# Expert weights fetched with a shrinking lead, and the stores of expert outputs moved from SP's queue to ACT's

## The chip, the cores and the metric

The kernel runs on one core of a Trainium2 chip. The metric is the device time of one execution in microseconds. The kernel before takes 445.03 us, the median of three runs (443.68 to 447.48).

## The reference

`x` has 4096 rows of 128 numbers, `adj` is a 4096 x 4096 matrix. Everything is float32.

```python
x = x + adj @ (layernorm(x) @ W.T + b)                 # the graph layer
z = layernorm(x)
logits = z @ Wr + br                                    # 64 experts
top, idx = top_k(logits, 2); gates = softmax(top)
for e in range(64):                                     # the experts, 128 -> 256 -> 128
    y = relu(z @ W1[e] + b1[e]) @ W2[e] + b2[e]
    out = out + combine[:, e:e+1] * y                   # combine holds the two gates of each row
x = x + out
```

Each row goes to two of the 64 experts, so 8192 row copies have to be worked on.

## The kernel before

**Graph layer and routing.** Up to about 230 us the kernel streams the adjacency matrix through SBUF and TensorE multiplies it with the normalised rows, in chunks of 512 rows. Each chunk is then normalised, its experts are chosen, and each row copy gets a slot such that the copies of one expert lie together. POOL writes the rows to these slots in DRAM (`dispatched_rows`).

**Expert blocks.** The slots make 128 blocks of 128 rows (`BLOCKS`), and all rows of a block have the same expert. In order, for each block n: TensorE transposes its rows (L805), VectorE copies them to SBUF (L644), TensorE makes the first layer (L812), ScalarE (ACT) applies relu in two instructions (L403), TensorE makes the second layer (L822), and VectorE copies the result into a ring of 16 places in `z_sb` (L666). TensorE works interleaved: transpose of n+2, first layer of n+1, second layer of n. `y_done` counts finished second layers, `y_ready` counts finished copies. The 128 blocks are four turns of 32 (`TURN`); the first and the last are written out, the two in the middle are one loop.

**Weights.** A block needs 128 x 514 numbers of weights, 257 KB. There are 32 homes for them, so the weights of block n go where those of n - 32 lay. SP issues them in order (L292). The first 32 are loaded without a wait on blocks; from block 32 on SP waits until `y_done` is n - 31. Every eight blocks SP loads eight expert numbers into registers first (L285).

**Rows in and out.** Rows come from `dispatched_rows` four blocks at a time, issued by ACT three such loads ahead, at blocks 3, 7, 11 and so on (L385). Results go four blocks at a time to `expert_rows` in DRAM; SP issues them (L277), each behind the weights of the fourth block of a group: the store of blocks 4q to 4q+3 stands behind the fetch for block 4q+35.

**Gathers and sums.** For each of the 32 tiles of 128 original rows, POOL gathers the two results of each row from `expert_rows` (L335, two gathers a tile). The gathers of tile t wait until blocks up to 66 + 2t, rounded up to four, are stored. The slots are such that no row of tile t lies further on. VectorE multiplies and adds them (L676), for tiles 0 to 19 between the last blocks and for the rest after them, and SP stores `out` four tiles at a time (L271), in the last turn between the stores of y.

Of the kernel before, what the change touches and what calls it, by code (L numbers as in the profile page):

```python
# [17 lines left out]
P = 128  # L18
# [16 lines left out]
GROUP = 4  # L35
BLOCKS = (N * K + E * (P - 1)) // P + 1
TURN = 32
YRING = 16
RINGS = TURN // YRING
QUAD = 4  # L40
QUADS = YRING // QUAD
# [6 lines left out]
TURNS = BLOCKS // TURN  # L48
# [11 lines left out]
SUM_AT = [max(BLOCKS - TURN + 1 + t, 80 + 5 * t // 2) for t in range(TILES)]  # L60
# [2 lines left out]


STORES = [(c * TPC, TPC) for c in range(OUTS - 1)] + [(TILES - TAIL - TAIL, TAIL), (TILES - TAIL, 1), (TILES - 1, 1)]
STORE_AFTER = {SUM_AT[t + n - 1] // QUAD: (t, n) for t, n in STORES if SUM_AT[t + n - 1] < BLOCKS}
assert BLOCKS == 128 and BLOCKS % TURN == 0 and TURNS == LATE


def gnn_moe(nc, x, adj_t, adj_tail, w_t, w_last, b, w_router, b_router, w_experts, b2, consts, out):  # L70
# [5 lines left out]
    y_dram = nc.dram_tensor("expert_rows", [ROWS, D], F32)  # L76

    with ExitStack() as ctx:
# [91 lines left out]
        y_sb = z_sb  # L170
# [5 lines left out]
        in_adj, in_zeros, in_h = adj_half // WCOLS, 16 * D // WCOLS, (TILES - YRING) * D // WCOLS  # L176
# [39 lines left out]
        y_done, y_ready = sem("y_done"), sem("y_ready")  # L216
        y_out = [sem(f"y_out{s}") for s in range(QUADS)]
# [5 lines left out]
        @block.sync  # L223
        def _(sp):
            xv = x.rearrange("(t p) d -> p t d", p=P)
            for g in range(TILES // GROUP):
                sp.dma_start(x_sb[:, g * GROUP:(g + 1) * GROUP, :], xv[:, g * GROUP:(g + 1) * GROUP, :]).then_inc(x_in[g], 16)
                sp.dma_start(adj_sb[:, g, :, :], adj_t[0, :, g * CPS:(g + 1) * CPS, :]).then_inc(adj_in[g], 16)
            sp.dma_start(cst[:, :], consts).then_inc(consts_in, 16)
            sp.dma_start(wt[:, :], w_t).then_inc(gnn_w_in, 16)  # L230
            sp.dma_start(last_bc[:, :], w_last.rearrange("(o d) -> o d", o=1).to_broadcast([P, D])).then_inc(gnn_w_in, 16)

            sp.dma_start(proj[D - 1:D, :], b.rearrange("(o d) -> o d", o=1)).then_inc(gnn_w_in, 16)
            sp.dma_start(wr[:, :], w_router).then_inc(router_w_in, 16)
            sp.dma_start(br_bc[:, :], b_router.rearrange("(o d) -> o d", o=1).to_broadcast([P, E])).then_inc(router_w_in, 16)
            sp.wait_ge(b2_zeroed, 1)
            for half in range(2):
                sp.dma_start(b2_sb[half * E:(half + 1) * E, half, :], b2).then_inc(router_w_in, 16)
            rows_z = rows_dram.ap().rearrange("(z p r) c -> z p (r c)", p=P, r=16)

            def load_chunk(j, zero_part):
                for s in range(SLOTS):
                    sp.wait_ge(adj_used, (j - 1) * SLOTS + s + 1)
                    sp.dma_start(adj_sb[:, s, :, :], adj_t[bass.ds(j, 1), :, s * CPS:(s + 1) * CPS, :].rearrange(
                        "o p c n -> p (o c) n")).then_inc(adj_in[s], 16)
                    if zero_part is not None and s % 2 == 1 and s < 7:
                        z = zero_part * 3 + s // 2
                        if z < rows_z.shape[0]:
                            if z == 0:
                                sp.wait_ge(zeros_set, 1)  # L250

                            sp.dma_start(rows_z[z], zeros[:, :]).then_inc(rows_zeroed, 16)

            for j in range(1, 4):
                load_chunk(j, j - 1)
            with sp.Fori(4, WHOLE) as j:
                load_chunk(j, None)
            for c in range(2):
                for h in range(SLOTS // 2):
                    s = c * SLOTS // 2 + h  # L260
                    sp.wait_ge(adj_used, (WHOLE - 1) * SLOTS + s + 1)
                    sp.dma_start(tail_sb[:, s, :, :], adj_tail[c, :, h * 2 * CPS:(h + 1) * 2 * CPS, :]).then_inc(adj_in[s], 16)


            ov = out.rearrange("(t p) d -> p t d", p=P)
            yv = y_dram.ap().rearrange("(l p u) c -> l p u c", u=QUAD, p=P)

            def store(t, tiles):
                ts = slice(t, t + tiles)
                sp.wait_ge(f_step, K * (t + tiles))  # L270
                sp.dma_start(ov[:, ts, :], x_sb[:, ts, :]).then_inc(stored, 16)  # L271

            def store_y(i, q):

                load = RINGS * QUADS * i + q
                sp.wait_ge(y_ready, QUAD * (load + 1))
                sp.dma_start(yv[bass.ds(load, 1), :, :, :].rearrange("o p u c -> p (o u) c"),  # L277
                             y_sb[:, q % QUADS * QUAD:(q % QUADS + 1) * QUAD, :]).then_inc(y_out[q % QUADS], 16)


            def load_turn(i):
                for m in range(TURN):
                    n = TURN * i + m
                    if m % LOOKUP == 0:
                        _, experts = nc.values_load_multi_w_load_instructions(  # L285
                            expert_row[0:1, bass.ds(n, LOOKUP)], engines=[mybir.EngineType.SP], min_val=0, max_val=E - 1,
                            skip_runtime_bounds_check_because="VectorE compares them with E as it makes them")
                    if isinstance(n, int) and n == TURN - in_h:
                        sp.wait_ge(adj_used, SLOTS * (WHOLE + 1))
                    if not isinstance(n, int) or n >= TURN:  # L290
                        sp.wait_ge(y_done, n - TURN + 1)
                    sp.dma_start(weights(m, 0, WCOLS), w_experts[bass.ds(experts[m % LOOKUP], 1), :, :].rearrange(  # L292
                        "o p c -> p (o c)")).then_inc(wb_in[m], 16)
                    if m % QUAD == QUAD - 1 and (not isinstance(n, int) or n >= TURN):
                        store_y(i - 1, m // QUAD)

            sp.wait_ge(experts_known, 1)
            sp.wait_ge(rows_zeroed, 16 * 8)
            sp.wait_ge(adj_used, SLOTS * WHOLE + SLOTS // 2)
            load_turn(0)  # L300
            sp.wait_ge(experts_known, 2)
            with sp.Fori(1, TURNS - 1) as i:
                load_turn(i)
            load_turn(TURNS - 1)
            for q in range(TURN // QUAD):
                store_y(TURNS - 1, q)
                if (BLOCKS - TURN) // QUAD + q in STORE_AFTER:
                    store(*STORE_AFTER[(BLOCKS - TURN) // QUAD + q])
            for t, tiles in STORES[len(STORE_AFTER):]:
                store(t, tiles)  # L310
            sp.wait_ge(stored, 16 * len(STORES))

# [27 lines left out]
        def _(act):  # L340
# [43 lines left out]
            def load_rows(load, slot):  # L384
                act.dma_start(xb[:, slot, :, :], rows_v[bass.ds(load, 1), :, :, :].rearrange(  # L385
                    "o p u c -> p (o u) c")).then_inc(xb_in[slot], 16)

            def relu_turn(i, last):
                for m in range(TURN):
                    n = TURN * i + m  # L390

                    q = m // QUAD
                    if m % QUAD == 3 and (not last or q + AHEAD < RINGS * QUADS):
                        load = RINGS * QUADS * i + q + AHEAD
                        if not isinstance(load, int) or load >= QUADS:
                            act.wait_ge(xbt_done, QUAD * (load - QUADS + 1))
                        load_rows(load, (q + AHEAD) % QUADS)
                    act.wait_ge(wb_in[m], 16 * (i + 1))
                    act.wait_ge(hid_done, n + 1)
                    if not isinstance(n, int) or n >= 2:  # L400
                        act.wait_ge(y_done, n - 1)
                    for f in range(HID // P):
                        last_f = act.activation(  # L403
                            hid_t[:, m % 2, f, :], bank[2 + m % 2][:, f * P:(f + 1) * P], ACT.Relu,
                            bias=weights(m, WCOLS - HID // P + f, WCOLS - HID // P + f + 1))
                    last_f.then_inc(hid_ready, 1)
                    if m == BIAS_AT[2]:
                        act.wait_ge(combt_done, PAIRS + i + 1)
                        act.wait_ge(bias_done, PAIRS + i)
                        act.copy(combine_t[:, 0:CHUNK // 2], combt_ps[:, 0:CHUNK // 2]).then_inc(combt_copied, 1)  # L410
# [5 lines left out]
            with act.Fori(1, TURNS - 1) as i:  # L416
                relu_turn(i, False)
            relu_turn(TURNS - 1, True)

        @block.vector  # L420
        def _(dve):
# [472 lines left out]
```

## Time and profile before

| | us |
|---|---|
| median of three runs | 445.03 |
| the profiled execution | 445.74 |
| its span, first to last instruction | 443.9 |
| first copy of an expert output to the last (L666) | 280.6 to 414.0 |
| first gather of expert rows to the last (L335) | 358.6 to 437.4 |

| engine | busy us | share of the span |
|---|---|---|
| TensorE, matmul | 392.4 | 88% |
| TensorE, weight load | 271.9 | 61% |
| VectorE | 238.5 | 54% |
| ACT | 131.7 | 30% |
| POOL | 125.7 | 28% |

The shares are means over stages that have different limits: the adjacency stage to about 230 us, the end of the routing to about 277, the blocks to 414, and the gathers to the end. The 40 slices of the page are 11.1 us each. The chain of waits is followed back from the last instruction and tells which engine the end depended on in each stretch.

### The profile page before, as it was taken

Reading aid. Unit: us, or ns where it says so; the run is one execution under the profiler, and the core shown is the slowest. Engines: PE = TensorE matmul, PEld = TensorE weight load, DVE = VectorE, ACT = ScalarE, POOL = GpSimd, SP = SyncE. Lnnn points to the kernel's source line nnn. Section 1 sums busy time; section 2 is a strip of 40 time slices with the busy share of each in tenths; the row PEclk is TensorE's granted clock in tenths of the full one; section 3 lists DMA queues with packets and bytes.
Section 4 is the critical chain, followed back from the end, with each engine's and each line's share of the span. In section 5 each row is a group of like instructions: output and inputs, shape, how many; then the busy total and the mean of one; then the engine's idle time right before and its main releaser. Section 6 shows DMA issues by size and latency. Waiting matters only on the chain.

```text
span 443.9 us, 7672 instructions
## 1 busy us (share of the span) xinstructions
PE 392.4 (88%) x2048; PEld 271.9 (61%) x2048; DVE 238.5 (54%) x1110; ACT 131.7 (30%) x338; POOL 125.7 (28%) x134
## 2 busy tenths in 40 slices
PE   3999999999999999999999755999999999999200
PEld 1444544545545444454687633999999999999200
DVE  5862364373472663633867865454554554786422
ACT  1011201312012112011122220556656656656100
POOL 2000000006742060150335313000000057777773
PEclk9999999999999999999999956899999999999755
DMA  8999999999998788897812992599999999976432
GB/s 317 402 395 425 429 425 426 427 427 425 425 375 310 278 317 289 283 325 285 288 50 61 390 379 96 179 346 367 365 391 390 384 386 386 400 237 194 123 96 60
DMA packets 51500, 139.30 MB, mean 314 GB/s; under 512 B 6929, under 2 KB 15634, under 8 KB 42258
## 3 DMA queue, kind: packets, MB, share of 16 engines
q1 hardware_dynamic: 42770, 122.21, 72.9%
q0 software_dynamic: 4096, 8.40, 6.1%
q10 hardware_dynamic: 4608, 8.39, 5.2%
q8 instruction: 11, 0.18, 0.2%
q14 instruction: 15, 0.12, 0.1%
HBM read 115.90 MB, written 23.07 MB: 313 GB/s over the span
## 4 chain that ended last, share of the span: by engine, by line
PE 80%; DVE 9%; POOL 4%; issue 3%; DMA 2%; POOLq 0%; ACT 0%; SPq 0%; DVEq 0%
PE acc L694 37%; PE bank L812 12%; PE bank L822 12%; PE acc L702 7%; POOL adj_sb L335 4%; PE bank L805 3%; PE acc L777 3%; PE bank L723 2%; PE bank L711 2%; DMA adj_sb<-adj_t 1%; PE acc L737 1%; PE bank L717 1%; DVE x_sb L622 1%; PE bank L731 1%; DVE x_sb L676 1%
## 5 line engine op out<-in xcount | busy, mean ns | idle before, releaser
L694 PE MATMUL acc<-adj_sb,z_sb 128*128 128x512 f32 x384 | 169.7, 594 | 0.0
L325 POOL DMA_INDIRECT dispatched_rows<-rows_sb,slot_of x64 | 62.9, 983 | 206.5 <-DMA dispatched_rows<-zeros 98.5
L694 PEld LDWEIGHTS acc<-adj_sb,z_sb 128*128 128x128 f32 x384 | 71.1, 190 | 80.4 <-issue 80.4
L335 POOL DMA_INDIRECT adj_sb<-expert_rows,slot_of x64 | 60.5, 946 | 105.6 <-DMA expert_rows<-z_sb 89.8
L666 DVE COPY z_sb<-bank 128x128 f32<-128x128 f32 x128 | 37.2, 291 | 54.7 <-PE bank L822 54.6
L403 ACT ACTIVATE hid_t<-bank,adj_sb 128x128 f32<-128x128 f32 x120 | 37.6, 364 | 23.7 <-PE bank L812 23.4
L644 DVE COPY xb_t<-bank 128x128 f32<-128x128 f32 x128 | 36.0, 282 | 4.3 <-PE bank L805 3.7
L822 PE MATMUL bank<-adj_sb,hid_t 128*128 128x128 f32 x240 | 37.0, 276 | 0.0
L812 PE MATMUL bank<-xb_t,adj_sb 128*128 128x128 f32 x240 | 36.8, 276 | 0.1
L805 PE MATMUL bank<-cst,xb 128*128 128x128 f32 x128 | 35.2, 277 | 1.0 <-DMA xb<-dispatched_rows 1.0
L403 ACT ACTIVATE hid_t<-bank,wb 128x128 f32<-128x128 f32 x88 | 27.6, 364 | 28.1 <-PE bank L812 27.7
L702 PE MATMUL acc<-adj_sb,z_sb 128*128 128x512 f32 x64 | 29.4, 623 | 7.3 <-DMA adj_sb<-adj_t 7.3
L676 DVE SCALAR_TENSOR_TENSOR x_sb<-adj_sb,gates,x_sb 128x128 f32<-128x128 f32 x64 | 22.4, 350 | 18.7 <-DMA adj_sb<-expert_rows,slot_of 17.6
L812 PEld LDWEIGHTS bank<-xb_t,adj_sb 128*128 128x128 f32 x240 | 31.5, 191 | 0.7 <-issue 0.6
L520 DVE TENSOR_TENSOR logits<-bank,br_bc 128x256 f32<-128x256 f32 (+1 forms) x9 | 3.6, 395 | 52.5 <-PE bank L723 52.5
L822 PEld LDWEIGHTS bank<-adj_sb,hid_t 128*128 128x128 f32 x240 | 31.5, 191 | 0.0
L357 ACT COPY agg_t<-acc 128x512 f32<-128x512 f32 (+1 forms) x9 | 4.8, 539 | 87.1 <-PE acc L694 68.6
L777 PE MATMUL acc<-adj_sb,z_sb 128*128 128x256 f32 x128 | 29.6, 382 | 0.0
L812 PE MATMUL bank<-xb_t,wb 128*128 128x128 f32 x176 | 28.0, 283 | 0.3 <-DVE xb_t L644 0.3
L822 PE MATMUL bank<-wb,hid_t 128*128 128x128 f32 x176 | 27.7, 281 | 0.0
L702 PEld LDWEIGHTS acc<-adj_sb,z_sb 128*128 128x128 f32 x64 | 12.7, 201 | 23.2 <-issue 14.2
L777 PEld LDWEIGHTS acc<-adj_sb,z_sb 128*128 128x128 f32 x128 | 23.6, 190 | 3.5 <-issue 0.7
(123 smaller groups left out, 444.1 us busy)
## 6 DMA issues: line engine op xcount, KB each, us to landing
adj_sb<-adj_t SPq DMA_DIRECT2D x56, 1024.0 KB, 12.0
adj_sb<-w_experts SPq DMA_DIRECT2D x60, 257.0 KB, 5.5
wb<-w_experts SPq DMA_DIRECT2D x44, 257.0 KB, 5.2
dispatched_rows<-zeros SPq DMA_DIRECT2D x8, 1024.0 KB, 20.3
adj_sb<-adj_tail SPq DMA_DIRECT2D x8, 1024.0 KB, 4.8
xb<-dispatched_rows ACTq DMA_DIRECT2D x32, 256.0 KB, 5.7
expert_rows<-z_sb SPq DMA_DIRECT2D x32, 256.0 KB, 5.5
zeros<-w_experts SPq DMA_DIRECT2D x12, 257.0 KB, 6.4
```

Source lines behind the costliest of these rows:

```text
L325: pool.indirect_dma_start(out=rows_dram[:, :], out_offset=bass.IndirectOffsetOnAxis(ap=slot_of[:, k, t:t + 1], axis=0), in_=rows_sb[:, t, ...
L335: pool.indirect_dma_start(out=pairs_sb[:, k, t, :], out_offset=None, in_=y_dram[0:written * QUAD * P, :], in_offset=bass.IndirectOffsetOnA ...
L403: last_f = act.activation(hid_t[:, m % 2, f, :], bank[2 + m % 2][:, f * P:(f + 1) * P], ACT.Relu, bias=weights(m, WCOLS - HID // P + f, WC ...
L644: dve.tensor_copy(xb_t[:, m % 2, :], bank[m % 2][:, 0:P]).then_inc(xbt_copied, 1)
L666: dve.tensor_copy(y_sb[:, y, :], bank[4 + m % 2][:, 0:D]).then_inc(y_ready, 1)
L676: dve.scalar_tensor_tensor(x_sb[:, t, :], pairs_sb[:, k, t, :], gates[:, k, t:t + 1], x_sb[:, t, :], ALU.mult, ALU.add).then_inc(f_step, 1)
L694: last = pe.matmul(bank_acc[:, :], z_sb[:, c, :], adj_sb[:, s, i, :], start=(c == 0), stop=(c == TILES - 1))
L702: last = pe.matmul(acc[0][:, :], z_sb[:, c, :], adj_sb[:, c // CPS, c % CPS, :], start=(c == 0), stop=(c == TILES - 1))
L777: last = pe.matmul(acc[j % 2][:, 0:TAIL * P], z_sb[:, t, :], tail_sb[:, s, t % (2 * CPS), :], start=(t == 0), stop=(t == TILES - 1))
L805: pe.transpose(bank[m % 2][:, 0:P], xb[:, q, m % QUAD, 0:D], ident).then_inc(xbt_done, 1)
L812: last = pe.matmul(bank[2 + m % 2][:, f * P:(f + 1) * P], weights(m, f * P, (f + 1) * P), xb_t[:, m % 2, :], start=True, stop=True)
L822: last = pe.matmul(bank[4 + m % 2][:, 0:D], hid_t[:, m % 2, f, :], weights(m, HID + f * D, HID + (f + 1) * D), start=(f == 0), stop=(f == ...
```

## The change

Three things change. SP's wait before a fetch of weights is `min(1 + 3 * (n - TURN) // 2, n - LEAD)` with a LEAD of 10 in place of `n - TURN + 1`: the lead over `y_done` is 31 blocks at block 32 and falls to 10 at block 74, where it stays. SP's loop over the two middle turns is written out. The stores of y rows are issued by ACT, behind the relus of blocks 5, 9, 13 and so on, and the last one behind all blocks; the stores of `out` stand together at the end of SP's program.

```diff
+LEAD = 10
...
-            def store_y(i, q):
-
-                load = RINGS * QUADS * i + q
-                sp.wait_ge(y_ready, QUAD * (load + 1))
-                sp.dma_start(yv[bass.ds(load, 1), :, :, :].rearrange("o p u c -> p (o u) c"),
-                             y_sb[:, q % QUADS * QUAD:(q % QUADS + 1) * QUAD, :]).then_inc(y_out[q % QUADS], 16)
...
-                    if not isinstance(n, int) or n >= TURN:
-                        sp.wait_ge(y_done, n - TURN + 1)
+                    if n >= TURN:
+                        sp.wait_ge(y_done, min(1 + 3 * (n - TURN) // 2, n - LEAD))
                     sp.dma_start(weights(m, 0, WCOLS), w_experts[bass.ds(experts[m % LOOKUP], 1), :, :].rearrange(
                         "o p c -> p (o c)")).then_inc(wb_in[m], 16)
-                    if m % QUAD == QUAD - 1 and (not isinstance(n, int) or n >= TURN):
-                        store_y(i - 1, m // QUAD)
...
-            with sp.Fori(1, TURNS - 1) as i:
+            for i in range(1, TURNS):
                 load_turn(i)
-            load_turn(TURNS - 1)
-            for q in range(TURN // QUAD):
-                store_y(TURNS - 1, q)
-                if (BLOCKS - TURN) // QUAD + q in STORE_AFTER:
-                    store(*STORE_AFTER[(BLOCKS - TURN) // QUAD + q])
-            for t, tiles in STORES[len(STORE_AFTER):]:
+            for t, tiles in STORES:
                 store(t, tiles)
...
+            def store_y(load, q):
+
+                act.wait_ge(y_ready, QUAD * (load + 1))
+                act.dma_start(yv[bass.ds(load, 1), :, :, :].rearrange("o p u c -> p (o u) c"),
+                              y_sb[:, q * QUAD:(q + 1) * QUAD, :]).then_inc(y_out[q], 16)
...
                     last_f.then_inc(hid_ready, 1)
+                    if m % QUAD == 1 and (m >= QUAD or not isinstance(i, int) or i >= 1):
+                        store_y(RINGS * QUADS * i + m // QUAD - 1, (m // QUAD - 1) % QUADS)
...
             relu_turn(TURNS - 1, True)
+            store_y(BLOCKS // QUAD - 1, QUADS - 1)
```

SP's program at the end of the last turn. The last fetches of weights (into `zeros` and `z_sb`) and what stands behind them; before:

```order
L292 DMA z_sb<-w_experts 128x514
L277 DMA expert_rows<-z_sb 128x512 [waits y_ready] x3
L271 DMA out<-x_sb 128x4x128 [waits f_step]
L277 DMA expert_rows<-z_sb 128x512 [waits y_ready]
L271 DMA out<-x_sb 128x4x128 [waits f_step]
L277 DMA expert_rows<-z_sb 128x512 [waits y_ready]
L271 DMA out<-x_sb 128x4x128 [waits f_step]
```

and now:

```order
L282 DMA zeros<-w_experts 128x514
L282 ISA [waits y_done]
L282 DMA z_sb<-w_experts 128x514
L282 ISA [waits y_done]
L282 DMA z_sb<-w_experts 128x514
L269 DMA out<-x_sb 128x4x128 [waits f_step] x7
```

No store of y rows is left in SP's program, and the stores of `out` stand behind the last fetch.

ACT's program in the last third of the first turn, from block 23 on (its homes in `adj_sb`, then `zeros`; the number behind wb_in is the block); before:

```order
L385 DMA xb<-dispatched_rows 128x512 [waits xbt_done]
L403 ACTIVATE hid_t<-bank,adj_sb 128x128 [waits y_done,hid_done,wb_in23]
L403 ACTIVATE hid_t<-bank,adj_sb 128x128
L403 ACTIVATE hid_t<-bank,adj_sb 128x128 [waits y_done,hid_done,wb_in24]
L403 ACTIVATE hid_t<-bank,adj_sb 128x128
L403 ACTIVATE hid_t<-bank,adj_sb 128x128 [waits y_done,hid_done,wb_in25]
L403 ACTIVATE hid_t<-bank,adj_sb 128x128
L403 ACTIVATE hid_t<-bank,zeros 128x128 [waits y_done,hid_done,wb_in26]
```

and now:

```order
L368 DMA xb<-dispatched_rows 128x512 [waits xbt_done]
L394 ACTIVATE hid_t<-bank,adj_sb 128x128 [waits y_done,hid_done,wb_in23]
L394 ACTIVATE hid_t<-bank,adj_sb 128x128
L394 ACTIVATE hid_t<-bank,adj_sb 128x128 [waits y_done,hid_done,wb_in24]
L394 ACTIVATE hid_t<-bank,adj_sb 128x128
L394 ACTIVATE hid_t<-bank,adj_sb 128x128 [waits y_done,hid_done,wb_in25]
L394 ACTIVATE hid_t<-bank,adj_sb 128x128
L376 DMA expert_rows<-z_sb 128x512 [waits y_ready]
L394 ACTIVATE hid_t<-bank,zeros 128x128 [waits y_done,hid_done,wb_in26]
```

The store of blocks 20 to 23 stands between the relus of blocks 25 and 26, and waits for the copy of block 23.

## Rows read from the trace of the kernel before

**Rows 1.** The page: the span, and the DMA engines' busy tenths in 40 slices.
```profile
span 443.9 us, 7672 instructions
...
DMA  8999999999998788897812992599999999976432
```

**Rows 2.** Chain that ended last, from 406 us on: start us, us, what.
```profile
406.31 2.32 DMA expert_rows<-z_sb
408.69 0.94 POOL adj_sb L335
...
437.41 2.50 DMA adj_sb<-expert_rows,slot_of
```

**Rows 3.** Timeline of POOL, first and last gather: start us, us, what, [idle before].
```profile
358.61 0.97 POOL L335 DMA_INDIRECT adj_sb<-expert_rows,slot_of  x1 [86.40 <-DMA expert_rows<-z_sb]
...
437.41 0.94 POOL L335 DMA_INDIRECT adj_sb<-expert_rows,slot_of  x1 [0.30 <-issue]
```

**Rows 4.** Line L666, copies of y: duration ns min/median/max, first and last start.
```profile
L666 DVE COPY z_sb<-bank x128: 278/292/293, 280.6 to 414.0; 128x128 f32<-128x128 f32 x128
```

**Rows 5.** Timeline from 350 to 353 us, around the store of blocks 64 to 67.
```profile
350.77 0.29 DVE L666 COPY z_sb<-bank 128x128 f32<-128x128 f32 x1 [0.51 <-PE bank L822]
...
351.28 0.46 SPq L277 DMA_DIRECT2D expert_rows<-z_sb  x1
...
351.54 0.62 ACT L403 ACTIVATE hid_t<-bank,wb 128x128 f32<-128x128 f32 x2 [0.59 <-PE bank L812]
...
352.24 0.53 PEld L822 LDWEIGHTS bank<-wb,hid_t 128*128 128x128 f32 x4
...
352.55 0.37 ACT L403 ACTIVATE hid_t<-bank,wb 128x128 f32<-128x128 f32 x1
...
352.77 0.34 ACTq L385 DMA_DIRECT2D xb<-dispatched_rows  x1
```

**Rows 6.** The page's DMA issues: queue, count, KB each, median us to landing.
```profile
wb<-w_experts SPq DMA_DIRECT2D x44, 257.0 KB, 5.2
xb<-dispatched_rows ACTq DMA_DIRECT2D x32, 256.0 KB, 5.7
expert_rows<-z_sb SPq DMA_DIRECT2D x32, 256.0 KB, 5.5
```

**Rows 7.** Windows: stretch, length, busy us (count) by engine, PEclk, DMA share, GB/s.
```profile
280.00:286.00 6.00, 6.00 (x54) 6.00 (x54) 2.89 (x12) 3.65 (x13) 0.00 (x0) 0.97 0.71 213
...
340.00:346.00 6.00, 6.00 (x57) 6.00 (x56) 2.99 (x13) 3.75 (x12) 0.00 (x0) 1.00 1.05 381
...
370.00:376.00 6.00, 6.00 (x56) 6.00 (x56) 2.92 (x13) 3.75 (x13) 4.63 (x5) 1.00 1.04 398
...
388.00:394.00 6.00, 6.00 (x52) 5.85 (x52) 5.38 (x21) 3.20 (x11) 4.47 (x6) 1.00 0.84 270
```

**Rows 8.** Line L277, landings of y stores issued in 288:290, 354:356, 376:378, 394:396.
```profile
DMA to landing us min/median/max: 4.1/4.1/4.1
...
DMA to landing us min/median/max: 6.1/6.1/6.1
...
DMA to landing us min/median/max: 8.9/8.9/8.9
...
DMA to landing us min/median/max: 2.4/2.4/2.4
```

**Rows 9.** Timeline of SP's queue: the next two stores of y rows.
```profile
355.51 0.43 SPq L277 DMA_DIRECT2D expert_rows<-z_sb  x1
...
360.38 0.42 SPq L277 DMA_DIRECT2D expert_rows<-z_sb  x1
```

**Rows 10.** Landings in 364:380: weights (line L292), then x loads (line L385).
```profile
DMA to landing us min/median/max: 5.6/8.5/9.8
...
DMA to landing us min/median/max: 5.7/5.7/5.7
```

**Rows 11.** Line L285, SP's loads of expert numbers: duration ns min/median/max.
```profile
L285 SPq TENSOR_LOAD <-expert_row x16: 521/551/1164, 240.4 to 372.9; - x16
```

More of the change, by code:

```diff
@@ L65 @@
 STORES = [(c * TPC, TPC) for c in range(OUTS - 1)] + [(TILES - TAIL - TAIL, TAIL), (TILES - TAIL, 1), (TILES - 1, 1)]
-STORE_AFTER = {SUM_AT[t + n - 1] // QUAD: (t, n) for t, n in STORES if SUM_AT[t + n - 1] < BLOCKS}
 assert BLOCKS == 128 and BLOCKS % TURN == 0 and TURNS == LATE
@@ L265, in _ @@
             ov = out.rearrange("(t p) d -> p t d", p=P)
-            yv = y_dram.ap().rearrange("(l p u) c -> l p u c", u=QUAD, p=P)
             def store(t, tiles):
@@ L287, in load_turn @@
                             skip_runtime_bounds_check_because="VectorE compares them with E as it makes them")
-                    if isinstance(n, int) and n == TURN - in_h:
+                    if n == TURN - in_h:
                         sp.wait_ge(adj_used, SLOTS * (WHOLE + 1))
-                    if not isinstance(n, int) or n >= TURN:
-                        sp.wait_ge(y_done, n - TURN + 1)
+                    if n >= TURN:
+                        sp.wait_ge(y_done, min(1 + 3 * (n - TURN) // 2, n - LEAD))
                     sp.dma_start(weights(m, 0, WCOLS), w_experts[bass.ds(experts[m % LOOKUP], 1), :, :].rearrange(
                         "o p c -> p (o c)")).then_inc(wb_in[m], 16)
-                    if m % QUAD == QUAD - 1 and (not isinstance(n, int) or n >= TURN):
-                        store_y(i - 1, m // QUAD)
             sp.wait_ge(experts_known, 1)
@@ L386, in load_rows @@
                     "o p u c -> p (o u) c")).then_inc(xb_in[slot], 16)
+            yv = y_dram.ap().rearrange("(l p u) c -> l p u c", u=QUAD, p=P)
+            def store_y(load, q):
+                act.wait_ge(y_ready, QUAD * (load + 1))
+                act.dma_start(yv[bass.ds(load, 1), :, :, :].rearrange("o p u c -> p (o u) c"),
+                              y_sb[:, q * QUAD:(q + 1) * QUAD, :]).then_inc(y_out[q], 16)
             def relu_turn(i, last):
```

## The prediction

> **What bounds the kernel now.** I read the page first: the span is 443.9 us, and the 16 DMA engines are at nine tenths or more from about slice 27 to slice 35 [rows 1]. The chain of waits then says which of the busy engines sets the end [rows 2]: it leaves the expert blocks with a store of y rows at 406.31 and is POOL from 408.69 on. The last gather starts at 437.41, and 6.5 us later (a landing of 2.50, two additions, the last store of out) the span is over. So TensorE is not the end, although it is busy until 414.
>
> The timeline of POOL shows how far back this chain really goes [rows 3]. POOL is idle for 86.40 us until a store of y rows lands, starts its first gather at 358.61 and its 64th at 437.41. That is (437.41 - 358.61) / 63 = 1.25 us for each, the 0.94 of a gather and a pause of 0.3. The gathers stand back to back for 79 us. **The end is the start of the first gather plus about 85 us.** Four blocks give work for four gathers (5.0 us); TensorE makes four blocks in about 4.2 us, since the copies of y of blocks 0 and 67 start at 280.6 and 350.77, 1.05 us apart on average [rows 4, 5]. POOL therefore falls behind the blocks, and what TensorE does after block 67 matters only if it loses more than POOL is behind.
>
> The first gather reads blocks 0 to 67. The copy of block 67 starts at 350.77 and SP issues its store at 351.28 [rows 5]; the gather starts at 358.61. These 7.33 us are one landing (I leave about 0.3 us of it to POOL's own pause before a gather). It is long because the DMA engines are full: a block needs 257 KB of weights and 64 KB each of x rows and y rows (a quarter of a 256 KB transfer) [rows 6], 0.394 MB, at 1.05 us a block 376 GB/s. The windows read 381 GB/s at a share of 1.05 in 340 to 346 [rows 7]. The median landing of the 32 y stores is 5.5 us, and the one at 355.51 took 6.1, against 2.4 us at 394, where no weights are loaded [rows 6, 8].
>
> **The change, part by part.**
>
> *The weights of blocks 32 to 73.* Before, block n is fetched when n - 31 outputs are done. Now the wait is min(1 + 3(n - 32)//2, n - 10): one fetch per 1.5 blocks until y_done is 64, and then one per block, ten behind. The demand up to block 64 falls to 2/3 x 0.263 + 0.131 = 0.307 MB per block, 293 GB/s, or 0.77 of the 381 measured when full. After block 64 (about 347 us) it is 376 GB/s again, just under 381. So the queue is nearly empty when block 67 is stored, and no longer some 5 us deep.
>
> *The y stores, from SP to ACT.* All 32 move. ACT issues the store of blocks 4q to 4q+3 behind both relus of block 4q+5; before, SP issued it as soon as the copy was there. The ACT rows show what that costs [rows 5]. The relu of block 69 starts at 351.54. The load of x rows that the program has behind a relu pair starts 0.22 us after the first relu of that pair (352.55, 352.77), so the store comes at about 351.8, **0.5 us later than SP did it**. The copy it waits for ended at 351.06, so the wait is empty. Its issue takes about 0.34 us. I take the cost for TensorE at zero: the x load of the same length is hidden, because the second relu is queued ahead of it and of a block of 1.01 us (351.54 to 352.55) the relu pair takes 0.62, so ACT has 0.39 us left. If that cover is gone, each store costs up to 0.34 + 0.08 (register work) = 0.42 us.
>
> *The stores of out* leave the places between the y stores on SP. They now stand behind the last fetch of weights (y_done 117, about 403 us instead of 380). The first ones are some 14 us late, the last ones wait for POOL as before: nothing at the end. *The unrolled loop on SP* removes register work and a branch from an engine that waits anyway: nothing.
>
> *The sum.* Let L be the landing of the store that decides. The first gather starts at 351.8 + L + 0.3; it started at 358.61, so the gain is 6.5 - L. The store of the next four blocks and the one after must not be later than POOL: they are issued 4.23 and 9.10 us behind the first [rows 5, 9] while POOL wants them after 5.0 and 10.0, which lets them land 0.8 and 0.9 us slower. L has two ends. From below it is the 2.4 us of the store at 394, at a share of about 0.84 or less [rows 7, 8]. From above it is the 6.1 us of the store at 355.51, with nothing relieved [rows 8]. The nearest row is the store at 288, just after the share was 0.71 and as it rises: 4.1 us [rows 7, 8]. At block 67 the engines have been at some 0.77 for 60 us and at 0.98 for 4 us, so I take 3.5 for the first store and 4.7 for the third, whose 0.9 is given: **L = 3.8, a gain of 2.7 us**, with ends at 0.4 and 4.1.
>
> x rows and y rows now share ACT's queue, apart from the weights. In the stretch from 364 to 380, where gathers ran beside the weights, weights on SP's queue landed after 8.5 us in the median and y stores on it after up to 8.9, but the x loads on ACT's queue after 5.7 [rows 8, 10]. That speaks for the move. The Trainium skill, DMA: Bandwidth & Descriptors, section "Issuing engines are not separate DMA queues", speaks against it: transfers from any engine run on the same 16 DMA engines, and another issuer saves only the time of issuing. By that rule the move itself gives nothing and only the thinner weights do. If this rule were all, and the engines filled up again by block 67, it would be the second rival below.
>
> The profiled execution took 445.74 us, 0.7 above the median of 445.03. 445.74 - 2.7 = 443.0 on its scale, 442.3 on that of the median.
>
> **What is late next.** The weights after block 73. A block's weights are wanted nine blocks after they are asked for, 9.1 us, less up to 0.6 us where SP first loads eight expert numbers (0.55 us) [rows 11]. With gathers beside them the DMA engines carried 398 GB/s, of which the gathers take 52 (a gather moves 128 rows of 512 bytes, 65.5 KB, in 1.25 us) [rows 3, 7]. About 345 are left for a demand of 376. Before, landings grew to at most 9.8 us at 380, about 22 us after the gathers began [rows 10]; growing from 3.5 instead of some 6.5, they reach 9 us near 400, where the last weights are fetched. TensorE may lose a few us in the last 25 blocks. This is hidden: the last copy of y started at 414.0 and was done at 414.3 [rows 4], its store landed some 2.3 us later (the landing at 406.31 [rows 2]), at 416.6, and the first of the four gathers that need it started at 437.41 - 3 x 1.25 = 433.66, 17 us later. Of that 14 are left when POOL starts 2.7 earlier.
>
> **Rivals.**
>
> *Faster still* (10 in 100): the store lands in 2.0 to 2.4 us and POOL never waits. Gain 4.1 to 4.5, about 440.7. For it: 2.4 was read at 394. Against it: there no weights were fetched at all, and here they are, at full rate from block 64 on.
>
> *No relief* (8 in 100): the y store lands in about 6 us although it has its own queue. Gain 0.4, 444.6. For it: the demand is back at 376 of 381 some 4 us before the store that counts. Against it: a queue needs time to fill.
>
> *Slower: ACT holds up TensorE* (8 in 100). If the issue on ACT delays the next relu, the next second layer starts late. 17 stores lie before the first gather. At 0.42 us each that is 7.1 us, less 2.7: 4.4 slower, 449.4. It decides from 2.7 / 17 = 0.16 us a store. For it: the relu pair of 351.54 ends at 352.16, and TensorE begins to load the hidden rows that it writes at 352.24 [rows 5]; there is little room. Against it: the x loads are issued in the same place at the same length, and the next relu is not late.
>
> *The lead of ten is too short* (4 in 100). It decides when TensorE ends over 14 us later. 53 blocks from 75 on at 1.01 + 14 / 53 = 1.28 us are 308 GB/s for weights, x and y. At 290 GB/s it is 1.36 us, 4 us beyond the slack, 446.5. Against it: about 345 were measured.
>
> **The numbers.** The forecast has 70 in 100, so the time is 442.3, with 440.5 to 444.6 as its own range. The range for 8 in 10 goes to 439.8, past the faster rival, and to 446.6, which takes in the spread of the runs, a weak form of the ACT delay and the short lead. About 1% (4.45 us) is what a measurement of this kernel can tell from no change. Faster by more: the faster rival at its end and a little of the forecast, 13. Slower by more: the stronger half of the ACT rival, half of the lead, and some spread, 10. Within 1%: 77.
>
> **What would show it.** The first gather at about 355.9 and still 64 of them 1.25 us apart; the y store of block 67 issued at 351.8 and landing in under 4 us; the DMA share at 0.75 to 0.8 from 300 to 345 and full until some 405; copies of y unchanged up to 350.8. It is wrong if copy 68 starts later than 351 (ACT), if the landing is 5 us or more, or if POOL has pauses over 0.3 us between gathers.

## The result and the profile after

The changed kernel takes 444.03 us, the median of 22 runs (442.56 to 445.47). The kernel before, timed beside it, takes 445.99 (443.68 to 448.82). The ratio is 0.9962, with a 95% interval of 0.9947 to 0.9978: a little faster, clear of noise, and within the 1% that the prediction counted as no change. A second comparison on another occasion gave 0.9996 (0.9974 to 1.0018). The two together leave 0.2 to 0.3%, about 1 us. The profiled execution took 443.82 us, against 445.74 before.

The page of the changed kernel, with the slices to compare with [rows 1]:

```profile
span 442.0 us, 7572 instructions
...
DMA  8999999999999797898811993499999999999832
GB/s 312 404 386 426 429 426 427 425 429 425 424 406 312 277 317 293 285 325 282 292 52 59 377 391 102 140 297 303 286 291 300 295 386 391 401 395 400 282 96 60
```

The same line of the page of the kernel before:

```profile
GB/s 317 402 395 425 429 425 426 427 427 425 425 375 310 278 317 289 283 325 285 288 50 61 390 379 96 179 346 367 365 391 390 384 386 386 400 237 194 123 96 60
```

The fetches are spread as the change says: 286 to 303 GB/s from slice 27 to 32 (before it was 346 to 391), then full to slice 37, where before the traffic fell off after slice 35. The digits of the DMA engines' busy share hide this, as both kernels read 9 there. The windows show it with more digits (columns as in [rows 7]); the first is the thin stretch, the second the one that holds most of the landing of the store that counts:

```profile
334.00:340.00 6.00, 6.00 (x57) 6.00 (x56) 2.92 (x13) 3.75 (x12) 0.00 (x0) 1.00 0.92 293
352.00:358.00 6.00, 6.00 (x52) 5.85 (x51) 2.65 (x11) 3.27 (x11) 1.22 (x2) 1.00 1.04 375
```

Around the copy of block 67, the timeline of the changed kernel answers to [rows 5] and, with POOL's first and last gather, to [rows 3]:

```profile
349.77 0.29 DVE L660 COPY z_sb<-bank 128x128 f32<-128x128 f32 x1 [0.51 <-PE bank L816]
...
350.54 0.37 ACT L394 ACTIVATE hid_t<-bank,wb 128x128 f32<-128x128 f32 x1 [0.60 <-PE bank L806]
350.76 0.36 ACTq L376 DMA_DIRECT2D expert_rows<-z_sb  x1
350.80 0.36 ACT L394 ACTIVATE hid_t<-bank,wb 128x128 f32<-128x128 f32 x1
```

```profile
356.47 0.97 POOL L318 DMA_INDIRECT adj_sb<-expert_rows,slot_of  x1 [85.26 <-DMA expert_rows<-z_sb]
...
435.55 0.94 POOL L318 DMA_INDIRECT adj_sb<-expert_rows,slot_of  x1 [0.30 <-issue]
```

The span is 1.9 us shorter. **Half of that does not belong to the change**: the copy of block 0 starts at 279.56 instead of 280.55, and up to there the change alters no step of any engine. Over the 14 profiles of this study, whose programs up to that point differ in nothing but the layout of the slots (in the two kernels with pairs of blocks, below), this start lies between 279.4 and 283.9. So I measure from the start of the copy of block 67:

| profile | blocks 1 to 67 | copy 67 to first gather | first to last gather | copy 67 to end |
|---|---|---|---|---|
| before | 69.20 | 7.84 | 78.80 | 93.1 |
| before, again | 69.28 | 7.84 | 79.08 | 93.4 |
| changed | 69.19 | 6.70 | 79.08 | 92.2 |
| changed, again | 69.51 | 6.03 | 79.06 | 91.6 |

The change gives 93.25 - 91.9 = 1.3 us behind copy 67, all of it in the wait for the first gather (1.5 us, less 0.1 in the row of gathers). Ahead of copy 67 it gains nothing, and one profile is 0.3 us longer there. The 0.2 to 0.3% of the times is about the same amount.

### The profile page after: what moved, and what is told of

It is laid out like the page before. It is cut to its first block, busy times and chain, and to the rows that moved or that the text cites. A ratio compares the mean times of both kernels' runs of the same rounds, so it can differ in the third digit from the quotient of the medians.

```text
span 442.0 us, 7572 instructions
## 1 busy us (share of the span) xinstructions
PE 393.4 (89%) x2048; PEld 272.0 (62%) x2048; DVE 238.3 (54%) x1110; ACT 131.4 (30%) x338; POOL 125.3 (28%) x134
## 4 chain that ended last, share of the span: by engine, by line
PE 80%; DVE 7%; DMA 6%; POOL 3%; issue 2%; POOLq 0%; ACT 0%; SPq 0%; DVEq 0%
PE acc L688 37%; PE bank L806 13%; PE bank L816 12%; PE acc L696 7%; PE bank L799 3%; DMA adj_sb<-w_experts 3%; PE acc L771 3%; POOL adj_sb L318 2%; PE bank L717 2%; PE bank L705 2%; DMA adj_sb<-adj_t 1%; PE bank L711 1%; PE bank L725 1%; DMA expert_rows<-z_sb 1%; POOL dispatched_rows L308 1%
```

## The experiments

All times in this section are from the start of the copy of block 67 in the profile of the kernel named, unless it says otherwise.

### The lead alone

Against the changed kernel: the y stores go back to SP (`stores_up_to` issues those whose blocks the fetch's wait covers), and ACT's are taken out. The loop over the middle turns stays written out.

```diff
+                        at = min(1 + 3 * (n - TURN) // 2, n - LEAD)
+                        stores_up_to(at - 1)
-                        sp.wait_ge(y_done, min(1 + 3 * (n - TURN) // 2, n - LEAD))
+                        sp.wait_ge(y_done, at)
...
+                        stores_up_to(at)
...
-                        store_y(RINGS * QUADS * i + m // QUAD - 1, (m // QUAD - 1) % QUADS)
```

> The lead of the changed kernel alone: weights are fetched by min(1 + 3(n - 32)//2, n - 10), but the stores of y rows stay on SP, each behind the first fetch whose wait its four blocks fulfil. Measured against the start of the copy of block 67, the first gather came after 7.84 us before and 6.70 us in the changed kernel. Theory A (the thinner stream of weights does the work, and the queue that issues the store matters little): the store is issued 0.5 us earlier than on ACT and lands behind one or two fetches, 5.5 to 6.0 us; first gather 6.0 to 6.6 us behind the copy, time within 0.3% of the changed kernel, 1 to 2 us under the kernel before. Rival B (ACT's own queue does the work): the store lands in 7 us as before, first gather 7.5 to 8 us behind the copy, time that of the kernel before.

First gather after 5.77 us, end after 91.2, ratio 0.9981 (0.9962 to 0.9999). Against the expectation of theory A the gather came still earlier (6.0 to 6.6 were expected). Again, beside later runs:

> The lead alone again, beside the other runs. If its 5.77 us from copy 67 to the first gather was no chance, it is 5.5 to 6.1 again, and 90.9 to 91.5 us from copy 67 to the end, 0.5 us less than the changed kernel (91.6 and 92.2), by the half microsecond that SP issues the store earlier than ACT. Rival (no difference to the changed kernel): 6.3 to 6.9.

First gather after 5.20, end after 91.3, ratio 0.9972 (0.9948 to 0.9995). The first gather was below what was expected, but the fifth had a pause of 0.91 us in place of 0.30, so the end fell where it was expected. The thinner stream alone gives 2.0 to 2.1 us behind copy 67, 0.7 more than the whole change in the mean.

### The move of the stores alone

Against the changed kernel, SP's wait is the old one again. The loop stays written out here too.

```diff
-                        sp.wait_ge(y_done, min(1 + 3 * (n - TURN) // 2, n - LEAD))
+                        sp.wait_ge(y_done, n - TURN + 1)
```

> The move of the stores alone: y rows are stored by ACT as in the changed kernel, and weights keep the old wait, y_done at n - 31. Theory A (thinner stream): the DMA engines stay full, the store lands in 6 to 7 us and is issued 0.5 us later, so the first gather comes 7.5 to 8.3 us behind the copy of block 67 and the time is that of the kernel before or up to 0.5 us longer. Rival B (own queue): the store lands in 5 to 5.7 us like the x loads, first gather 6.3 to 6.9 us behind the copy, time that of the changed kernel.

First gather after 6.30 us, end after 91.9, ratio 0.9984 (0.9962 to 1.0006). Theory A as I had put it fell here: with the DMA engines as full as before (1.03 to 1.05 in the windows from 300 to 358), the store lands earlier from ACT's queue. Again:

> The move alone again (stores on ACT, weights with the old wait). In the first look the store landed about 5.0 us after its issue although the DMA engines were full, against 7.0 in both looks at the kernel before. If the own queue does this, the first gather is again 6.0 to 6.6 us behind copy 67 and 91.6 to 92.2 us remain to the end. Rival (chance): 7.5 to 8.3 us behind it, no gain.

First gather after 6.65 (0.05 above the bound of the expectation), end after 92.0, ratio 0.9966 (0.9943 to 0.9989). So it was no chance. From issue to first gather it was 7.33 us in both profiles of the kernel before, and 5.31 and 5.66 with the move alone. **With either half alone the store lands about 2 us earlier, and both together give no more than one of them**: 5.71, 5.04 and 6.02 (the last in the profile with four gathers left out) for both, 5.26 and 4.70 for the lead alone.

These rows are from the second profile of the move alone:

```profile
353.47 0.36 ACTq L376 DMA_DIRECT2D expert_rows<-z_sb  x1
...
359.13 0.97 POOL L318 DMA_INDIRECT adj_sb<-expert_rows,slot_of  x1 [87.52 <-DMA expert_rows<-z_sb]
```

and these from the second one of the kernel before:

```profile
350.74 0.49 SPq L277 DMA_DIRECT2D expert_rows<-z_sb  x1
...
358.07 0.98 POOL L335 DMA_INDIRECT adj_sb<-expert_rows,slot_of  x1 [86.43 <-DMA expert_rows<-z_sb]
```

Not all of these 2 us need belong to the queue. In the kernel before, SP comes out of its loop just ahead of this store and loads the next eight expert numbers. The row of that load, and SP's next fetches:

```profile
L285 SPq TENSOR_LOAD <-expert_row x1: 1011/1011/1011, 347.9 to 347.9; - x1
...
349.11 2.12 SPq L292 DMA_DIRECT2D wb<-w_experts  x4
```

The load took 1.01 us (0.78 in the second profile), and the next four fetches, three of them held up by it, went out in 2.1 us right in front of the store. With the move alone it took 0.53 and 0.52 us, and the same four were spread over 3.2 us. No kernel was run that lacks this burst and nothing else, such as one with the loop alone written out, so no run says how much of the 7.33 us it was. What the queue does by itself is better seen in the 12 y stores issued from 300 to 349, the landings that were recorded of them before and with the move alone:

```profile
DMA to landing us min/median/max: 5.1/5.7/6.5
...
DMA to landing us min/median/max: 4.3/4.8/5.6
```

The second profile of the kernel before has 5.8 to 6.7 there. So at full DMA engines the move is worth about 1 us to a store away from the burst, and from 364 to 380, beside the gathers, 2 to 3 (7.3 to 8.9 before, 5.8 and 5.9 with the move alone).

### The thin stream drawn out past the store

```diff
-                        sp.wait_ge(y_done, min(1 + 3 * (n - TURN) // 2, n - LEAD))
+                        sp.wait_ge(y_done, min(1 + 71 * (n - TURN) // 50, n - LEAD))
```

> The changed kernel with the thin stream of weights drawn out: min(1 + 71(n - 32)//50, n - 10), so that one fetch per block begins at y_done 72 and not at 64, behind the store that the first gather needs. Theory (in the changed kernel the fetches that start at y_done 64, 4 us ahead of that store, fill the engines again, share 0.92 to 1.04, and cost it 1.5 us of landing): the store lands in about 4.0 us as those at 308 to 342 do, the first gather comes 5.2 to 5.6 us behind the copy of block 67 instead of 6.70, the end is 1 to 1.5 us earlier than in the changed kernel. Rival (the 5.7 us from issue to gather are POOL's start and x loads on ACT's queue, not weights): first gather still 6.5 to 6.9 us behind the copy and the same time as the changed kernel.

First gather after 5.17 us, of which 4.18 lie behind the issue. So the fetches that start one per block at y_done 64 cost the store 0.9 to 1.8 us (5.04 to 6.02 in the changed kernel; one profile of this one). But the end came after 92.0, no earlier than in the changed kernel and not the 1 to 1.5 us earlier that the theory said; ratio 0.9988 (0.9963 to 1.0013). The timeline of POOL in this kernel shows where it went:

```profile
357.57 0.97 POOL L318 DMA_INDIRECT adj_sb<-expert_rows,slot_of  x1 [84.05 <-DMA expert_rows<-z_sb]
...
368.63 0.94 POOL L318 DMA_INDIRECT adj_sb<-expert_rows,slot_of  x1 [1.32 <-DMA expert_rows<-z_sb]
```

The ninth gather needs the store of blocks 72 to 75 and waits 1.0 us longer than the usual 0.30. Most of the 1.2 us that the first gather wins over the changed kernel's mean is given back there.

The same with the stores on SP and the slope `67 * (n - TURN) // 46`:

> The stores of y rows on SP, each behind the fetch whose wait it fulfils, and the thin stream of weights drawn out to y_done 68: min(1 + 67(n - 32)//46, n - 10). It joins what was best in each run so far: SP issues the store 0.5 us earlier than ACT (lead alone: first gather 5.77 us behind the copy of block 67), and a stream that stays thin until that store cut its landing by 1.5 us (drawn out to 72: 5.17, but then the ninth gather waited 1.0 us for the store of blocks 72 to 75). Theory: first gather 4.6 to 5.2 us behind the copy, of which up to 0.5 us is lost again at the fifth or ninth gather, so 1.0 to 1.5 us less than the changed kernel and 2 to 2.5 less than before, from copy 67 to the end. Rival (the landing does not go with the stream): 5.8 us and the time of the lead alone.

First gather after 5.41 (4.6 to 5.2 was the theory), a pause of 0.48 at the fifth, end after 91.35: no better than the lead alone (91.2 and 91.3). The ratio was the lowest of the kernels that do all the work, 0.9952 (0.9932 to 0.9973), but the stretch behind copy 67 does not explain it, so I do not count it as better than the lead alone.

### Four gathers left out

```diff
-                for k in range(K):
+                for k in range(K if t < TILES - 4 else 1):
```

> The changed kernel without the second gather of the last four tiles (4 of 64 gathers are left out, so those tiles add something else for their second result). Theory (the gathers stand back to back at 1.25 us each and set the end): 4 x 1.25 = 5.0 us shorter than the changed kernel, about 439.0. Rival (the end hangs on the last blocks, their stores or VectorE's sums): under 1.5 us shorter.

440.55 us, the median of four runs, ratio 0.9865 (0.9842 to 0.9888). From copy 67 the end came after 87.5 instead of 91.9: 4.4 us less, although the first gather was late in this profile (7.01); first to last gather took 74.3 instead of 79.1. The theory said 5.0. POOL's row of gathers is the end.

### A lead of seven

```diff
-                        sp.wait_ge(y_done, min(1 + 3 * (n - TURN) // 2, n - LEAD))
+                        sp.wait_ge(y_done, min(1 + 21 * (n - TURN) // 13, n - 7))
```

> The changed kernel with a lead of 7 blocks in place of 10, one fetch per block beginning at y_done 64 as in it: min(1 + 21(n - 32)//13, n - 7). Theory (late weights cost TensorE time in the last blocks, and POOL's queue of gathers hides it): blocks from about 85 on are slower, the last copy of y comes 3 to 8 us later than in the changed kernel (there 135.8 us behind the first copy), and the end, measured from the first gather, moves by under 0.5 us as long as the last store lands before POOL wants it, 14 us of slack. Rival (the ten-block lead already costs time at the end): the end moves by as much as the last copy.

The last copy of y comes 68.7 us behind copy 67, against 65.6 and 65.7 in the changed kernel and 63.25 before. The end came after 91.8, as in the changed kernel. 5.5 us of late weights on TensorE cost nothing at the end. Ratio 0.9973 (0.9951 to 0.9996).

### The two kernels again

> The changed kernel once more, nothing else: a second look at its profile and more times. In two profiles that share this part of the program the first gather came 6.70 and 7.01 us behind the start of the copy of block 67. Theory: 6.5 to 7.1 again, with the copies of blocks 1 to 108 at the same distances as before; the time differs from run to run mainly by when the blocks start (first copy at 279.6 to 282.4 so far), so a profiled span may differ by 2 us with everything behind the first copy equal. Rival: the start of the blocks is 1 us earlier in every run of the changed kernel (279.6 against 280.6), so the change acts ahead of the blocks too.

First gather after 6.03, below what was expected, and blocks 1 to 67 took 0.3 us longer than in the first profile, where the same was expected; the start of the blocks at 279.88. Only this pair (279.6 and 279.9) would speak for an earlier start in the changed kernel; the profile with four gathers left out has the same program up to there and starts at 282.4. So that rival falls.

> The kernel before once more, for a second look at the landing of the store that counts. Theory: first gather again 7.3 to 8.0 us behind the start of the copy of block 67 (7.84 in the first profile). Rival (the 7.84 was one slow landing, as its neighbours landed in 5.3 to 6.1): 6.3 to 6.9, and with it most of the difference to the changed kernel would be chance.

7.84 again, at the hundredth.

### Three stores cut in two

The stores are on SP here, as with the lead alone. If the end is the first gather plus 85 us, the first gather should be made to wait for less. It needs blocks up to 65, and the stores go by fours.

```diff
+HALVED = (16, 17, 18)
...
+                if load in HALVED:
+                    pieces += [(QUAD * load + 2, load, 0, 1), (QUAD * load + 4, load, 1, 2)]
...
-                dve.tensor_scalar(slot_p[:, :, qs], slot_i[:, :, qs], P - 1, 2, ALU.bitwise_and, ALU.logical_shift_left)
+                dve.tensor_scalar(slot_p[:, :, qs], slot_i[:, :, qs], P - 1, 1, ALU.bitwise_and, ALU.logical_shift_left)
```

> The lead alone (stores on SP), and three stores cut in two: those of blocks 64 to 67, 68 to 71 and 72 to 75 go as two stores of two blocks, so that the first gather needs only blocks up to 65. For this the slots are laid out in pairs of blocks instead of fours, so that rows of x and y move in pieces of 1 KB instead of 2, and VectorE's middle loop is written out. Theory (the end is the first gather plus 85.5 us): the first gather comes 2.0 us earlier, 3.7 to 4.3 us behind the start of the copy of block 67 instead of 5.77, and from copy 67 to the end it is 89.2 to 90.2 us instead of 91.16 (93.1 to 93.4 before): about 0.7% under the kernel before. Rival (POOL's later gathers wait for the stores of blocks 68 to 79 instead): the first gather is early, pauses of 1 to 2 us show among the first 13 gathers, and the end stays at 91.

> The control of the kernel with cut stores: the same layout in pairs (pieces of 1 KB) and the same unrolled loop, with no store cut. Theory: smaller pieces take the DMA engines longer, so the store that counts lands up to 0.5 us later: first gather 5.7 to 6.4 us behind copy 67, 91.1 to 91.8 us from it to the end. Rival (smaller pieces fill the engines and late weights hold up TensorE before block 67): blocks 1 to 67 take over 69.5 us instead of 69.2.

The control, `HALVED = ()`, behaved as expected: first gather after 6.10, end after 91.8, ratio 0.9970 (0.9950 to 0.9991). With the stores cut, the first gather came after 4.85 us, 1.25 earlier than in the control and not 2.0, and the end after 91.3; ratio 0.9970 (0.9942 to 0.9997). The rival's pause is there, at the 13th gather, the first that needs blocks 76 to 79:

```profile
373.75 0.94 POOL L359 DMA_INDIRECT adj_sb<-expert_rows,slot_of  x1 [1.11 <-DMA expert_rows<-z_sb]
```

Three ways to an earlier first gather all end after 91.2 to 91.35 us (the lead alone in both profiles, the slope to 68 on SP, the cut stores). In three of these four profiles POOL had a pause behind the first gather, at the fifth or the 13th, so there the stores of blocks 68 to 79, which come at TensorE's pace and land while the engines are full, are the next bound, some 0.6 us under the changed kernel. The fourth, the first profile of the lead alone, had none: its 91.2 is its first gather at 5.77 and the 85.4 us behind it.

## Why the prediction was right or wrong

**What bounds the kernel: right.** The end is a row of gathers of 1.25 us from the landing of one store on. Leaving four out took 4.4 us away behind copy 67, and 4.8 between the first gather and the last.

**ACT's cost: right.** The store is issued 0.99 us behind the start of the copy of block 67 in the changed kernel, against 0.51 before: 0.48 later, where 0.5 was forecast. Blocks 1 to 67 take 69.19 and 69.51 us against 69.20 and 69.28 (the table above). The ACT rows above show the issue at 350.76 with the second relu at 350.80, undisturbed. The sign that the prediction named for this rival could not have told: it was "copy 68 later than 351", but copy 68 starts at 352.06 in the kernel before and at 351.05 in the changed one, both about 1.3 us behind copy 67.

**The landing L: this step failed.** I took 3.8 us and a gain of 6.5 - 3.8 = 2.7. Measured from issue to first gather it was 5.71 and 5.04 (6.02 in the profile with four gathers out), less 0.3 for POOL an L of 5.4 and 4.7, and a gain of 1.1 and 1.8. This lies inside the bounds of 2.4 and 6.1, but in their upper half, and 5.4 meets the prediction's own sign of being wrong, a landing of 5 us or more. Two things were wrong in it.

First, I divided 293 GB/s by 381 and called the engines 0.77 busy. They read 0.92 at 293 GB/s. Two rows of the kernel before could have said so: 0.71 at 213 GB/s and 0.84 at 270 [rows 7] are 0.98 and 0.91 when taken to 293. Three stores of the thin stretch landed in 3.7 to 4.0 us, where I took 3.5 for the first store and the rival "faster still" 2.0 to 2.4. This row gives the store in the window 342:344 of the changed kernel:

```profile
DMA to landing us min/median/max: 4.0/4.0/4.0
```

Second, I held that a queue needs time to fill and gave the fetches from y_done 64 on nothing. They cost 0.9 to 1.8 us, as the stream drawn out to 72 shows.

The starting point was high as well. The 7.33 us were put down to full DMA engines, but the landings recorded from 300 to 349, at the same full engines, were 5.1 to 6.7 us in the two profiles, and the burst of four fetches in front of this one store is in none of the prediction's terms. Part of the gain that did come may be the end of that burst.

**The move and the rule of the Trainium skill.** The prediction weighed the x loads, which landed sooner on ACT's queue than the y stores on SP's [rows 8, 10], against the rule of the Trainium skill (DMA: Bandwidth & Descriptors, "Issuing engines are not separate DMA queues") that another issuer saves only the time of issuing. With full engines the move alone cut issue to gather from 7.33 to 5.31 and 5.66 us, and the landings of the stores from 300 to 349, away from the burst, from 5.7 to 4.8 in the median. By that rule alone these would have stayed. The same page, section "Queues, rings and completion order", says that each DMA engine takes turns between the queue rows that have work; this fits a store that no longer stands behind several fetches of weights, and the run agrees with it, though it does not show the turns themselves. The rival "no relief" had a gain of 0.4 us; 1.1 and 1.8 came, the first of them nearer to the rival than to the 2.7 of the forecast.

**The third store: right in kind, wrong in size.** I took 3.5 us for the first store and 4.7 for the third, 1.2 apart, so the third decided, at 4.7 - 0.9 = 3.8. In the changed kernel the third store landed after 5.2 us, no later than the first, which decided. As soon as the first was quicker, another did: with the stream drawn out to 72 the first took 4.18 us from issue to gather and the third 6.4, 2.2 apart, which is the pause at the ninth gather; with the cut stores it was the fourth (at the 13th).

**The short lead: right.** The last copy of y is 2.3 us later than before behind copy 67, and it is hidden. The waits of the changed kernel for late weights, and the longest of them:

```profile
PEld bank L806 <- DMA adj_sb<-w_experts: 2.1, 4, 1.2
PE bank L806 <- DMA adj_sb<-w_experts: 1.1, 2, 0.9
...
396.88 0.52 PEld L806 LDWEIGHTS bank<-xb_t,adj_sb 128*128 128x128 f32 x4 [1.16 <-DMA adj_sb<-w_experts]
```

The landings grew faster than I worked out: 9.7 to 11.5 us for weights asked for at 384 to 388, where 9 was forecast near 400. The chain of waits even runs through one of these and through the last blocks:

```profile
388.56 12.06 DMA adj_sb<-w_experts
...
415.64 3.08 DMA expert_rows<-z_sb
```

Yet the lead of seven made them later by 3 us without moving the end. A chain names what came last at one step. POOL's pause before the gather at 418.03, which this store is said to release, was 0.30 as before every other: it had landed in time.

**The time.** 442.3 was forecast and 444.03 came, inside the range. But 1.0 of the 1.7 us between them is that the kernel before took 445.99 beside it and not 445.03. The sum promised 2.7 us, and behind copy 67 the profiles show 1.3, half of it. Of the 1.9 us between the two profiled executions, 1.0 is the start of the blocks, on which no step of the prediction bears.

**What stays open.** Why the two halves do not add. With either, the landing is about 2 us shorter, and with both no more. On ACT's queue the store has an x load issued 0.9 us behind it, and on SP's it stands behind one or two fetches; no run here separates these. One thing is common to both halves and to the whole change: the burst of fetches in front of the store is gone. By the landings of the stores around it (5.7 and 6.0 us in the median, and 0.3 for POOL, against 7.33) it may be worth some 1 us of each of the 2. That is an estimate, and no run isolates it.

## What to carry to other kernels

Where an engine works through a fixed row of jobs behind one transfer, time that transfer, and then the three behind it: winning on the first moved the bound to the next within a microsecond here. Look also at what the issuing engine did just ahead of it, in more than one place of the loop. Read how loaded the DMA engines are from the landings of like transfers in a window with the same mix, not from bytes over the highest rate. And before a change of 0.3% is explained, measure from a mark that lies behind everything the two kernels have in common; here the common part wandered by 4 us between profiles.

## What the hardware showed that was not expected

While all 16 DMA engines were full, stores of 256 KB landed about 1 us sooner on the queue of another engine (median 4.8 us against 5.7 and 6.0 from 300 to 349, for the landings that were recorded), and 2 to 3 us sooner when gathers ran beside them (5.8 and 5.9 against 7.3 to 8.9). The one that counts was 2 us quicker from issue to gather (5.31 and 5.66 us against 7.33), of which a burst of fetches in the kernel before may be a part. On the old queue, with the thinned stream of weights, it took 5.26 and 4.70 us. At 293 GB/s the DMA engines read a share of 0.92, at 381 GB/s one of 1.05 with this mix: the share moves less than the bytes do, and the landings tell more (3.7 to 4.0 against 5.1 to 6.5 us). Cutting a store of 256 KB in two did not make the first half land sooner: from the issue of the store of blocks 64 and 65 at 351.68 to the gather at 357.91 it was 6.2 us, against 5.6 for the whole store in the control.
